# Two output-projection products placed inside the last attention step, and one group of weight sums placed behind a normalisation

**Profiler page.** One profiled execution on the slowest core, in us unless ns is written; L12 is line 12 of the kernel. 1 busy time (PEld: TensorE's weight loads), 2 busy tenths in 40 slices (PEclk: granted clock), 3 DMA queues, 4 the chain that ended last, 5 costly groups with the idle time before them and its releaser, 6 DMA issues.

```text
span 1739.1 us, 24843 instructions
## 1 busy us (share of the span) xinstructions
PE 1725.5 (99%) x8613; PEld 1518.2 (87%) x8613; DVE 964.3 (55%) x1497; ACT 699.9 (40%) x1358; POOL 945.8 (54%) x779
## 2 busy tenths in 40 slices
PE   9999999999999999999999999999999999999998
PEld 8988998889999988988998898889888988888886
DVE  3511112634344457875787588757657365555568
ACT  3221212234343457743773377337613223333332
POOL 2546452245555548874877476735534345455553
PEclk9999999999999999999999999999999999999999
DMA  9878886256768668854683377334222212121124
GB/s 291 276 264 280 276 283 225 84 157 215 225 202 267 207 198 297 281 161 140 219 255 114 129 234 246 111 98 159 81 85 85 85 37 74 55 66 49 55 78 171
DMA packets 196855, 296.31 MB, mean 170 GB/s; under 512 B 19248, under 2 KB 159024, under 8 KB 195888
## 3 DMA queue, kind: packets, MB, share of 16 engines
q1 hardware_dynamic: 196784, 295.41, 52.4%
HBM read 197.10 MB, written 98.27 MB: 170 GB/s over the span
## 4 chain that ended last, share of the span: by engine, by line
PE 82%; DMA 8%; issue 4%; POOL 4%; SPq 2%; DVE 1%; ACT 0%; POOLq 0%; DVEq 0%; ACTq 0%
PE bank L1997 25%; PE bank L1998 25%; PE bank L1999 25%; PE bank L2214 5%; DMA weight_sums_scratch<-slab_raw 3%; POOL slab_raw L924 2%; DMA slab_raw<-in_slabs 2%; DMA k_ctx_scratch<-small_region 1%; SPq L634 1%; POOL tile_region L960 1%; DMA slab_raw<-in_wkv 1%; DMA tile_region<-in_ctxT 1%; POOL small_region_unrounded L982 1%; DMA mid_region<-k_latents_scratch 0%; PE bank L2336 0%
## 5 line engine op out<-in xcount | busy, mean ns | idle before, releaser
L960 POOL TENSOR_TENSOR tile_region<-tile_region,small 128x487 f32<-128x487 f32 x224 | 220.9, 1022 | 69.5 <-DVE small L1605 69.3
L1997 PE MATMUL bank<-mid_region 128*128 128x488 f32 (+4 forms) x532 | 219.1, 412 | 1.0 <-DVE mid_region L1660 0.5
L1999 PE MATMUL bank<-mid_region 128*128 128x488 f32 (+4 forms) x532 | 199.5, 375 | 0.0
L1998 PE MATMUL bank<-mid_region 128*128 128x488 f32 (+4 forms) x496 | 185.7, 374 | 0.0
L1997 PE MATMUL bank<-mid_region,act_region 128*125 128x512 f32 (+3 forms) x448 | 174.7, 390 | 0.1
L1999 PE MATMUL bank<-mid_region,act_region 128*125 128x512 f32 (+3 forms) x448 | 174.3, 389 | 0.0
L1232 ACT ACTIVATE tile_region<-bank,small 128x487 f32<-128x487 f32 x224 | 153.5, 686 | 29.7 <-DVE small L1609 29.7
L1998 PE MATMUL bank<-mid_region,act_region 128*125 128x512 f32 (+3 forms) x418 | 162.7, 389 | 0.0
L1264 ACT ACTIVATE mid_region<-bank 125x512 fp32r<-125x512 f32 x224 | 136.5, 612 | 56.1 <-PE bank L2214 56.1
L1609 DVE TENSOR_REDUCE small<-bank 128x1 f32<-128x487 f32 x224 | 145.7, 651 | 22.8 <-PE bank L1999 22.8
L944 POOL TENSOR_TENSOR slab_split<-slab_raw,slab_split 128x512 fp32r<-128x512 f32 x64 | 87.2, 1366 | 130.0 <-ACT slab_split L1187 130.0
(11 more groups left out here) (245 smaller groups left out, 4325.3 us busy)
## 6 DMA issues: line engine op xcount, KB each, us to landing
slab_raw<-in_slabs SPq DMA_DIRECT2D x112, 256.0 KB, 3.5
q_scratch<-y_region SPq DMA_DIRECT2D x16, 1792.0 KB, 8.1
mid_region<-q_scratch SPq DMA_DIRECT2D x32, 896.0 KB, 6.9
slab_raw<-in_slabs SPq DMA_DIRECT2D x37, 512.0 KB, 3.6
weight_sums_scratch<-slab_raw SPq DMA_DIRECT2D x32, 512.0 KB, 5.4
v_scratch<-slab_split SPq DMA_DIRECT2D x8, 1536.0 KB, 8.0
slab_raw<-weight_sums_scratch SPq DMA_DIRECT2D x48, 256.0 KB, 5.0
mid_region<-v_scratch SPq DMA_DIRECT2D x32, 384.0 KB, 3.2
```

Source lines behind the costliest of these rows:

```text
L960: pool.tensor_tensor(PR[i][:, 0:KEYS], PR[i][:, 0:KEYS], rrow[:, i:i + 1].broadcast_to([P, KEYS]), ALU.mult).then_inc(s_pn, 1)
L1997: pe.matmul(out_ap, w[0], a[0], start=first, stop=False)
L1998: pe.matmul(out_ap, w[0], a[1], start=False, stop=False)
L1999: return pe.matmul(out_ap, w[1], a[0], start=False, stop=last)
```

**Starting point.**

| | before |
|---|---|
| median of the runs | 1739.41 us |
| time of the profiled execution | 1740.91 us |
| its span | 1739.1 us |
| PE busy | 1725.5 us (99%) |
| PE weight loads busy | 1518.2 us (87%) |
| DVE busy | 964.3 us (55%) |
| ACT busy | 699.9 us (40%) |
| POOL busy | 945.8 us (54%) |
| L960, normalisation, 224 tiles | 220.9 us, 1022 ns each |
| L2214, transposes, 896 | 134.4 us, 273 ns each |
| PE's share of the chain that ended last | 82% |

**Computes.**

```python
# x: (8, 112, 1024), ctx: (8, 375, 1024), float32; 32 heads of 128, 4 key/value heads
h = concat([ctx, layernorm(x)], axis=1)                 # 487 keys per batch
q = (layernorm(x) @ Wq).reshape(b, 112, 4, 8, 128)      # Wq (1024, 4096)
k = (h @ Wk).reshape(b, 487, 4, 128)
v = (h @ Wv).reshape(b, 487, 4, 128)
p = softmax(einsum('bqhgd,bkhd->bhgqk', q, k) / sqrt(128))
o = einsum('bhgqk,bkhd->bqhgd', p, v).reshape(b, 112, 4096)
x = x + o @ Wo                                          # Wo (4096, 1024)
x = x + layernorm(relu(z @ up)**2 @ down + routed(z)) * gamma + beta   # z = layernorm(x)
```

**Modification.** Product 0 and product 1 of SEG2 are issued inside the last attention step, ahead of the transposes of tile 3 and of tile 6. They write the score banks 0 and 1, which the last step does not use, instead of two of the four banks that go round, and the two products that followed them in those banks no longer wait for them. DVE's additions keep their place. In the first head, the fourth group of weight sums (i = 3) is put behind POOL's normalisation of the same step, where the first three already are.

```diff
+N_IN_STEP = 2
...
         def gb(c):
-            return GB[(c - C_SEG2) % 4]
+            return bank[c - C_SEG2] if 0 <= c - C_SEG2 < N_IN_STEP else GB[(c - C_SEG2) % 4]
...
-                    late = kv == 0 and i < 3
+                    late = kv == 0 and i < 4
...
             def bank_free(c):
 
-                pe.wait_ge(s_ev, c - 3)
+                if not 0 <= c - C_SEG2 - 4 < N_IN_STEP:
+                    pe.wait_ge(s_ev, c - 3)
...
-            def attention(n, s, loads, scores, ev):
+            def attention(n, s, loads, scores, ev, row_product=None):
 
                 for i in range(QT):
+                    if i == 3 and row_product is not None:
+                        pe.wait_ge(s_exp, QT * n)
+                        row_product(0)
+                    if i == 6 and row_product is not None:
+                        row_product(1)
                     pe.wait_ge(s_pn, QT * (n - 1) + i + 1)
...
+            def first_row_product(j):
+
+                attention_rows(NKV - 1, SEG2[j][1])
+                rows_group(C_SEG2 + j, SEG2[j], P_SEG2, ROW_SLABS, rows_of_attention, SEG2[j][1])
+
             n = NKV * B - 1
             attention(n, 1, loads_of_qk(n, 1), True, None)
-            attention(n + 1, 0, 0, False, None)
+            attention(n + 1, 0, 0, False, None, first_row_product)
...
             for j, g in enumerate(SEG2):
                 c, what = C_SEG2 + j, g[0]
+                if j < N_IN_STEP:
+                    continue
```

More of the change, by code:

```diff
@@ L2298, in _ @@
                     attention(n, 1 - j, loads_of_qk(n, 1 - j), True, C_SEG2 if j == 0 else None)
-            n = NKV * B - 1
-            attention(n, 1, loads_of_qk(n, 1), True, None)
-            attention(n + 1, 0, 0, False, None)
             def rows_group(c, g, p0, order, acts, r):
@@ L2307, in rows_group @@
                 row_product(c, c, [(WS[slot_of(p)], 2 * order[p - p0][0]) for p in g[3]], acts, r)
+            def first_row_product(j):
+                attention_rows(NKV - 1, SEG2[j][1])
+                rows_group(C_SEG2 + j, SEG2[j], P_SEG2, ROW_SLABS, rows_of_attention, SEG2[j][1])
+            n = NKV * B - 1
+            attention(n, 1, loads_of_qk(n, 1), True, None)
+            attention(n + 1, 0, 0, False, None, first_row_product)
             def part_group(c, g, tiles, k0, nk, w0):
```

**Estimate beforehand.** PE, busy for 99% of the span, was taken to bound the kernel. From 1739.4 us, 0.7 us (last step) and 0.8 us (first head) were subtracted, giving 1737.9 us, between 1736.0 and 1740.2 us.

**After the run.** Change in run time: -0.17%.

| | before | after |
|---|---|---|
| median of 14 runs each | 1740.24 us (1738.77 to 1747.53) | 1738.24 us (1736.74 to 1739.49) |
| time of the profiled execution | 1740.91 us | 1736.74 us |
| its span | 1739.1 us | 1734.9 us |

The ratio after to before is 0.9983, 95% interval 0.9975 to 0.9992, which is 3.0 us less (1.4 to 4.4); the medians differ by 2.0 us. The two profiled executions differ by 4.2 us, twice the difference of the medians, so the first question is where those 4.2 us lie.

A forecast was written before the change was run, and what follows sets the result against it.

The forecast's parts named there:

- the two terms: Last attention step: 0.7 us won; first head, fourth step: net 0.8 us won.
- The last step wins 0.7 us: Last attention step: it ends 2.1 us later, but 2.8 us of products are gone behind it; 0.7 us won.
- The first head wins 1.1 us: First head, fourth step: normalisation starts up to 3.1 us earlier, so PE's 1.1 us wait for POOL goes.
- About 0.3 us come back, as a new wait for the next normalisation: First head: next normalisation starts no earlier, PE asks 1.1 us sooner; about 0.3 us return as wait, net 0.8 us.
- No other wait becomes binding behind the step: Last attention step and behind it: no wait of DVE or of a slab should become binding.

**Why the prediction was right, and where its terms were off.**

The prediction was 1737.9 us (1736.0 to 1740.2), within half a per cent of before; measured were 1738.24 us against 1740.24. The main cause of the outcome is that PE, busy for 99% of the span, has two idle stretches less: one in the last attention step, worth 0.95 us, and one in the first head, where POOL now normalises a step's tiles ahead of its weight sums instead of behind them, worth 1.07 us at first, of which 0.54 us were left at the end of the attention. In the two traces that makes 1.5 us, as forecast in sum (0.7 + 0.8). That the sum agrees so well is luck: the two terms were off in opposite directions, and the forecast time also started from 1739.4 us, 0.8 below the median of the 14 runs.

**The last step wins 0.7 us, all of it by the first product.** The mechanism was right, the size too small. From the last normalisation to the end the kernel took 495.77 and 495.85 us in two executions before, 494.82 us after; with the products moved alone 494.83, with the first product moved alone 494.78. The second product, ahead of the transposes of tile 6, only pushed the wait behind them along, as forecast: 0.28 us of idle time ahead of the last value product before and after. Put behind those transposes instead, it won another 0.48 us (494.35).

What was mis-sized is the idle time ahead of tile 3's transposes. The prediction took the 0.72 us that the profile prints there, which counts from the modelled end of the last transpose before it. By starts it is more: after the change the first product began 1.23 us after the start of the same twelve transposes (1242.76, 1243.99), while their record is 1.48 us long. Before, those transposes began at 1246.00 us and the next at 1248.20: 2.20 - 1.23 = 0.97 us. That is the gain of 0.95 us, within the reading. The product took 1.45 us there and pushed tile 3's transposes by 0.48, not 0.7 us, and the whole step grew by 1.82 us (10.24 us before from the first transposes to the first product behind the step, 12.06 after) instead of 2.1.

**What ends that idle stretch.** The profile names POOL, and the prediction filled the stretch without asking. It is DVE's copy of tile 0 out of the bank that tile 3 needs: with three idle score banks for tiles 3 to 5 PE did sixteen transposes in one row and the step ended 0.34 us sooner with no product moved at all.

**The first head wins 1.1 us.** Right. The 1.08 us of waiting for POOL are gone, and PE reached the output products 1.07 us sooner (93.63 us after the first full normalisation before, 92.56 after). Over all traces it is 93.34 to 94.18 us with the old order of the weight sums (six) and 92.56 to 92.94 with the new one (three), 0.9 us less by the means.

**About 0.3 us come back, as a new wait for the next normalisation.** The place was wrong. In the kernel after, the next normalisation did begin no earlier (52.66 us after the first full one before, 52.90 after), but no wait of PE for it is in the trace. What came back between the two profiles is 0.55 us, in the output products behind the attention of the first head: two operations that DVE and POOL had started 0.05 us apart changed places. DVE's then took 3.15 us instead of 0.95, since POOL's 2.4 us operation had begun 0.07 us before it, and PE waited for what DVE does next. The five traces in which POOL's came first took 79.55 to 79.99 us for that stretch, the four in which DVE's came first 79.21 to 79.23; and with nothing added to the kernel after but a wait that holds POOL behind DVE, it fell from 79.78 to 79.22 us.

That the new order of the weight sums makes POOL come first is not shown. POOL's operation came first in both traces with the new order and no added wait, but also in three of the six with the old order; the other edits of those three act only in the last attention step, so spread alone can turn the meeting either way. By the means of these traces the stretch is 0.3 us longer with the new order (79.79 against 79.49): the size that was forecast, by luck, since the mechanism is another one. What the new order wins in the first head as a whole is clear: from the first full normalisation to the second head it took 172.34 and 172.59 us with it and 172.86 to 173.73 in the six traces without, 0.7 us less by the means.

DVE's operation and POOL's both read two tiles in SBUF. The Trainium skill, "SBUF — State Buffer", section "Who interferes with whom", says that a DVE instruction with two SBUF inputs contends with a GpSimd instruction that reads SBUF and that the order of issue decides who blocks. By that rule, the traces agree: 3.15 us for DVE when POOL came first, 3.16 us for POOL's first operation instead of about 2.4 when DVE came first.

**No other wait becomes binding behind the step.** Right: the distance from the last normalisation to the end fell by just what the step itself gave, and PE has no idle time ahead of its output products there, while DVE did its first six additions to Y in one row (from 1257.40 us, 3.79 us).

**The unchanged part.** The ratio of the runs gives 3.0 us less (1.4 to 4.4), an interval that just includes the 1.5 us of the two traces; the profiles' 4.2 us does not measure the change. 2.7 us of it lie in the projection stage ahead of the attention, where the same program alone gave 652.78 and 655.71 us for the first full normalisation. Over all nine traces that mark lies between 649.98 and 658.02 us. Whether the change shifts that stage by a fraction of its spread stays open; the traces are too few for it.

**What to carry to other kernels.**

A piece of independent work fills a wait only where it stands behind everything that the wait depends on: ask, for the place where it goes in, whether the instructions that it delays are the ones that end the next wait. Size an idle stretch from start to start, not from the modelled end of the record before it. When the gain is smaller than the spread of a stage that was not touched, cut the span at marks and compare the stretch around the change; and when an engine is brought forward by a microsecond, look for pairs of operations on DVE and POOL that were nearly level before.

**What the runs showed of the hardware.**

A DVE subtraction of 128x768 with both inputs in SBUF took 0.95 us, and 2.99 to 3.15 us when a POOL subtraction over 128x1024 had begun 0.07 to 0.23 us before it. The lost time is counted as busy in the profile and has no releaser: one such row adds 2.2 us to DVE's busy time with the work unchanged. The other way round, when DVE's had begun 0.05 us earlier, POOL's took 3.16 us instead of 2.4. Twelve transposes of 128x128 occupy PE for 1.23 us from their start to that of the next matmul, though the record of the twelve is 1.48 us long; the idle time printed behind them as 0.72 us was 0.97 us by the starts.
